# The first attention's carry in a bank of its own, its causal mask as a product, and norms moved to POOL

## The edit

Four parts. (1) The carry of A has its row sums computed from the exponentials of the early block (64 rows, 64 keys) by `first_sum` one step before the back, its products in bank pB, and its stages beside those of the values; in steps with A in the back, expert products 0, 1 and 3 use pA and product 2 uses pB. The transpose of the output is placed ahead of the second half of the scores. (2) The causal mask of A's scores is added by a product of identity and mask ahead of the scores, so DVE takes the maxima straight from PSUM, without the add into `sc`. (3) ACT copies the early block of A's scores from PSUM into `Pq`, which POOL then shifts by the maxima. (4) The last operation of every layer norm is on POOL, directly behind the power, instead of on DVE.

```diff
+def bank_of_product(i, p, x):
+    v = slot_at(i, p - 3)
+    return (0, 0, 1, 0)[x] if v and v[0] == "A" else x % 2
...
 # PE, scores
+                    if st == "A":
+                        pe.matmul(bank_of("S", k, j)[:].rearrange("p (g c) -> p g c", g=NQ), ident_bf[:],
+                                  causal_bf[:].unsqueeze(1).to_broadcast([128, NQ, 128]),
+                                  start=True, stop=False, skip_group_check=True)
...
-                                         splitT[r0:r0 + 24, u % 2, 1, g, 0:m], start=True, stop=True)
+                                         splitT[r0:r0 + 24, u % 2, 1, g, 0:m], start=st != "A", stop=True,
+                                         skip_group_check=True)
...
 # PE, back_pcs; back_pcs_T, back_kv, back_lin and their readers likewise go from pO to pB
-                pe.wait_ge(s_first_exp, n * NB + (b + 1))
-                pe.wait_ge(s_yo, k + 1)
+                expert_bank_free(pe, "C", n, b)
-                        last = pe.matmul(pO[32 * j:32 * j + 32, 0:SEG], carry_block(g, j), Pq[:, b % 2, j, g, :],
+                        last = pe.matmul(pB[32 * j:32 * j + 32, 0:SEG], carry_block(g, j), Pq[:, b % 2, j, g, :],
...
 # PE, expert_products
-                if x < 2 and gate:
-                    reach(pe, s_h, n * NC + c - 1)
...
-                bank, hi, lo = (pA, pB)[x % 2], w1h if gate else v1h, w1l if gate else v1l
+                what = "G" if gate else "V"
+                expert_bank_free(pe, what, n, c)
+                bank, hi, lo = expert_bank(what, n, c), w1h if gate else v1h, w1l if gate else v1l
...
 # PE, step
                 if g: scores_split(g)
+                if v: back_pcs(v)
                 expert_products(i, p, 0)
                 if v: values(v)
+                if v: back_pcs_T(v)
                 expert_products(i, p, 1)
                 if g: scores(g, 0)
                 if v: back_oT(v)
+                if v: back_kv(v)
                 if h: queries_T(h, g)
                 misc_product(i, p, 0)
+                if f: front_xT(f, g, h)
+                if v: back_lin(v)
                 if gates: expert_products(i, p, 2)
                 else: expert_out_product(expert_out(i, p, 0))
-                if f: front_xT(f, g, h)
                 if early: back_yT(v)
-                if v: back_pcs(v)
...
                 if early: back_out(v)
-                if v: back_pcs_T(v)
+                elif v: back_yT(v)
...
                 if g: scores(g, 1)
-                if v: back_kv(v)
                 misc_product(i, p, 1)
+                if v and not early: back_out(v)
                 expert_out_product(expert_out(i, p, 1))
-                if v: back_lin(v)
                 if h: scores_T(h, 1)
-                if v and not early: back_yT(v)
                 misc_product(i, p, 2)
-                if v and not early: back_out(v)
...
 # ACT, in a step behind queries_T (half 0) and behind the second misc product (half 1)
+            def early_block(slot, half):
+                for j in (2 * half, 2 * half + 1):
+                    act.wait_ge(s_masked, 4 * k + (j + 1))
+                    reach(act, s_pcsT, n * NB + b - 1)
+                    act.activation(Pq[0:SEG, b % 2, j, :, :],
+                                   bank_of("S", k, j)[0:SEG, :].rearrange("p (g c) -> p g c", g=NQ)[:, :, 0:SEG],
+                                   ACT.Copy).then_inc(s_early, 1)
...
 # POOL
-            def back_rstd(slot):
+            def back_norm(slot):
...
+                pool.tensor_scalar(dst_of[st][:, b, :], res[:, u % 2, :], mv[:, u % 2, 0:1], rstd[:, u % 2:u % 2 + 1],
+                                   ALU.subtract, ALU.mult).then_inc(s_ln[st], 1)
...
-            def group_rstd(s, n):
+            def group_norm(s, n, src, dst):
...
+                for b in range(NB):
+                    pool.tensor_scalar(dst[:, b, :], src[:, b, :], gmv[s][:, b, 0:1], grs[s][:, b:b + 1],
+                                       ALU.subtract, ALU.mult).then_inc(s_gln[s], 1)
...
 # DVE, scores
+                    if st == "A":
+                        dve.tensor_reduce(smax[:, u % 2, j, :], bank_of("S", k, j)[:].rearrange("p (g c) -> p g c", g=NQ),
+                                          AX.X, ALU.max).then_inc(s_masked, 1)
+                        continue
...
 # DVE, behind the front projection and the residual of a step, for slot h
+            def first_sum(slot):
+                dve.wait_ge(s_first_exp, na + 1)
+                dve.tensor_reduce(zq[:, 0], Pq[0:SEG, b % 2], AX.X, ALU.add).then_inc(s_zq, 1)
+                dve.reciprocal(zq[:, 1], zq[:, 0]).then_inc(s_zq, 1)
+                dve.tensor_tensor(carry_diagonal(), zq[:, 1].rearrange("p j g -> p g j"),
+                                  decay[:].rearrange("p (g j) -> p g j", g=NQ), ALU.mult).then_inc(s_rl, 1)
```

More of the change, by code:

```diff
@@ L88, in expert_out, with expert_bank_uses @@
     return (n, c) if 0 <= n < NG else None
+def bank_of_product(i, p, x):
+    v = slot_at(i, p - 3)
+    return (0, 0, 1, 0)[x] if v and v[0] == "A" else x % 2
+def expert_bank_uses():
+    uses = []
+    for i, p in PROGRAM:
+        v = slot_at(i, p - 3)
+        uses += [(1, "C", v[2], v[1])] if v and v[0] == "A" else []
+        n, r = expert_step(i, p)
+        if n is not None:
+            uses += [(bank_of_product(i, p, x), "V" if r % 2 else "G", n, 4 * (r // 2) + x) for x in range(4)]
+    return uses
 PROGRAM = [(i, p) for i in range(LAST + 1) for p in range(STEPS if i < LAST else TAIL)]
@@ L116 @@
 SLOTS = [slot for i, p in PROGRAM if (slot := slot_at(i, p))]
+EXPERT_USES = expert_bank_uses()
+EXPERT_BANK = {use[1:]: use[0] for use in EXPERT_USES}
+BEFORE = {use[1:]: next((u[1:] for u in EXPERT_USES[:at][::-1] if u[0] == use[0]), None)
+          for at, use in enumerate(EXPERT_USES)}
 E_END = {n: max(k for st, b, m, k, u in SLOTS if (st, m) == ("E", n)) for n in range(NG)}
@@ L266, in decoder @@
         s_splitT, s_splitT_ev = sem("s_splitT"), sem("s_splitT_ev")
-        s_score, s_masked, s_max, s_piece, s_back, s_rest, s_shift = (sem(n) for n in (
-            "s_score", "s_masked", "s_max", "s_piece", "s_back", "s_rest", "s_shift"))
+        s_score, s_masked, s_early, s_max, s_piece, s_back, s_rest, s_shift = (sem(n) for n in (
+            "s_score", "s_masked", "s_early", "s_max", "s_piece", "s_back", "s_rest", "s_shift"))
         s_qT2, s_qT2_ev = sem("s_qT2"), sem("s_qT2_ev")
@@ L275, in decoder @@
         s_rz, s_rzt, s_yo = sem("s_rz"), sem("s_rzt"), sem("s_yo")
-        s_rl, s_pcs, s_vp, s_kv, s_kvm, s_lin, s_lin_ev = (sem(n) for n in (
-            "s_rl", "s_pcs", "s_vp", "s_kv", "s_kvm", "s_lin", "s_lin_ev"))
+        s_zq, s_rl, s_pcs, s_vp, s_kv, s_kvm, s_rsum, s_lin, s_lin_ev, s_ylin = (sem(n) for n in (
+            "s_zq", "s_rl", "s_pcs", "s_vp", "s_kv", "s_kvm", "s_rsum", "s_lin", "s_lin_ev", "s_ylin"))
         s_y = sem("s_y")
@@ L325, in bank_free, with expert_bank, expert_bank_free @@
                     eng.wait_ge(s_ddve, DDVE * n + {2: 1, 3: 3, 5: 7, 6: 8, 7: 9, 9: 13, 10: 14, 11: 18}[part])
+        def expert_bank(what, n, c):
+            return (pA, pB)[EXPERT_BANK[what, n, c]]
+        def expert_bank_free(eng, what, n, c):
+            if BEFORE[what, n, c] is None:
+                return
+            what, n, c = BEFORE[what, n, c]
+            if what == "G":
+                eng.wait_ge(s_gelu, n * NC + (c + 1))
+            elif what == "V":
+                eng.wait_ge(s_h, n * NC + (c + 1))
+            else:
+                eng.wait_ge(s_ylin, n * NB + (c + 1))
         def heads(t):
@@ L576, in back_pcs_T @@
                 pe.wait_ge(s_pcsT_ev, n * NB + (b + 1))
-                pe.transpose(pO[0:SEG, 128:256], pcsT[:], ident[:]).then_inc(s_pcs, 1)
+                pe.transpose(pB[0:SEG, 128:256], pcsT[:], ident[:]).then_inc(s_pcs, 1)
             def back_kv(slot):
@@ L837, in exp @@
                                    ACT.Exp).then_inc(s_exp, 1)
+            def early_block(slot, half):
+                st, b, n, k, u = slot
+                if st != "A":
+                    return
+                for j in (2 * half, 2 * half + 1):
[4 more added lines that the diff above has]
+                                   ACT.Copy).then_inc(s_early, 1)
             def first_exp(slot):
@@ L852, in back_pcs @@
                 act.wait_ge(s_pcsT, n * NB + (b + 1))
-                act.activation(pcsT[:], pO[:, 0:SEG], ACT.Copy).then_inc(s_pcsT_ev, 1)
+                act.activation(pcsT[:], pB[:, 0:SEG], ACT.Copy).then_inc(s_pcsT_ev, 1)
             def back_oT(slot):
@@ L884, in expert_gelu @@
                 reach(act, s_h, n * NC + c - 3)
-                act.activation(G[0:m, c % 4, :], (pA, pB)[x % 2][0:m, :], ACT.Gelu).then_inc(s_gelu, 1)
+                act.activation(G[0:m, c % 4, :], expert_bank("G", n, c)[0:m, :], ACT.Gelu).then_inc(s_gelu, 1)
             def agent_xT(misc):
@@ L926, in step @@
                 if h: queries_T(h)
```

(60 more changed lines are left out.)

100 lines of the change are left out of this document (47 added, 53 removed).

## What the kernel has to compute

```python
# first attention: H=16 heads of Dh=8, r=2 segments of seg=64
scores = jnp.where(causal, q @ k.T / sqrt(Dh), -inf)
att = softmax(scores);  out_t = att @ v
awc = att.reshape(b, H, r, seg, L) * exp(index_decays)
pcs = awc.sum(axis=-2)                      # column sums of each segment
# carry: segment 1 gets the column sums of segment 0
w = outs / (outs.sum(-1) + 1e-5)
kv = einsum('bhrs,bshd,bshe->brhde', w, k, v)
out_lin = einsum('brlhd,brhde->bhrle', qc, kv)
y = (tw * out_t + (1 - tw) * out_lin) @ Wc.T
...
x = layernorm(x + attn0(x))                 # A
x = layernorm(x + cross0(x, ctx))           # B, 120 keys, masked
x = layernorm(x + experts(x))               # C: 8 experts, top 2, gelu(x w1) * (x v1) @ w2
x = layernorm(x + agent(x))                 # D
x = layernorm(x + cross1(x, ctx, mask))     # E
x = layernorm(x + fp8_linear(x))            # F
```

## Baseline

| | |
|---|---|
| time, median of 3 runs (lowest to highest) | 1652.83 us (1650.24 to 1653.17) |
| the profiled execution's own time | 1655.71 us |
| its span | 1653.9 us |
| busy: PE / DVE / ACT / POOL | 81% / 64% / 47% / 41% |
| mean granted clock of PE | 0.888 of full speed |
| chain that ended last | PE 29%, issue 16%, DVE 14%, POOL 10%, ACT 5% |
| maxima of A's scores (DVE, L1202, 128x1024) | 64 times, 77.9 us |
| A's early block less its maxima (POOL, L1002, 64x1024) | 32 times, 60.7 us |
| POOL waiting for a variance before its power (L1025) | 537.9 us |

### One profiled run, no edit

The page is one execution under the profiler, slowest core; times in us unless marked ns, Lnnn a source line. Parts: engine busy times, 40 slices in busy tenths (PEclk is TensorE's granted clock), DMA queues, the critical chain, the costliest instruction groups (busy, mean ns, idle before and its releaser), DMA issues.

```text
span 1653.9 us, 35568 instructions
## 1 busy us (share of the span) xinstructions
PE 1333.9 (81%) x13578; PEld 911.4 (55%) x13578; DVE 1050.6 (64%) x2600; ACT 779.4 (47%) x1431; POOL 671.7 (41%) x1211
## 2 busy tenths in 40 slices
PE   3775778888898888978898888988898988988464
PEld 1453446555665565645565565655665566656342
DVE  3453557466667667676776677776776686666453
ACT  2332445554465444644556445644556446535131
POOL 3423333245434543455333544355244453353531
PEclk9655789999999899998999799989999799999565
DMA  5000000100000000100000000100000000001000
GB/s 134 2 28 22 7 2 14 31 1 2 14 13 20 1 15 8 31 1 2 14 20 19 2 14 13 26 2 1 21 20 12 2 1 12 22 7 25 0 8 7
DMA packets 43289, 24.63 MB, mean 15 GB/s; under 512 B 23408, under 2 KB 42992, under 8 KB 43120
## 3 DMA queue, kind: packets, MB, share of 16 engines
q1 hardware_dynamic: 40704, 21.43, 4.9%
q10 hardware_dynamic: 2416, 0.91, 0.2%
HBM read 20.24 MB, written 2.10 MB: 14 GB/s over the span
## 4 chain that ended last, share of the span: by engine, by line
PE 29%; issue 16%; DVE 14%; POOL 10%; ACT 5%; DVEq 0%; POOLq 0%; ACTq 0%
DVE sc L1192 4%; PE pY L635 4%; PE pR L532 3%; PE pR L486 2%; POOL Pq L1002 2%; ACT P L835 2%; PE pO L545 1%; DVE smax L1202 1%; PE pR L673 1%; PE pA L661 1%; PE pO L554 1%; PE pB L661 1%; POOL split L964 1%; PE pA L662 1%; PE pA L663 1%
## 5 line engine op out<-in xcount | busy, mean ns | idle before, releaser
L835 ACT ACTIVATE P<-pR 120x512 f32<-120x512 f32 (+1 forms) x384 | 208.4, 595 | 270.9 <-PE pR L532 269.7
L1025 POOL TENSOR_TENSOR rstd<-ve,half 128x1 f32<-128x1 f32 x96 | 54.6, 568 | 537.9 <-DVE ve L1279 537.9
L1202 DVE TENSOR_REDUCE smax<-sc 128x8 f32<-128x960 f32 (+1 forms) x192 | 225.0, 1172 | 3.2 <-issue 0.3
L635 PE MATMUL pY<-w,ffn_buf 128*128 128x128 f32 (+1 forms) x1536 | 217.4, 286 | 8.5 <-DVE ffn_buf L1355 6.4
L1192 DVE TENSOR_TENSOR sc<-pR,mask 128x480 f32<-128x480 f32 x256 | 155.6, 649 | 92.6 <-issue 36.3
L635 PEld LDWEIGHTS pY<-w,ffn_buf 128*128 128x128 f32 (+1 forms) x1536 | 191.1, 195 | 18.2 <-issue 9.3
L964 POOL TENSOR_SCALAR split<-qk 128x128 f16<-128x128 f32 (+1 forms) x288 | 89.2, 334 | 221.6 <-ACT vaug L810 141.2
L820 ACT ACTIVATE splitT<-pM 128x1024 f16<-128x1024 f16 x96 | 98.5, 1026 | 79.4 <-PE pM L472 79.2
L1192 DVE TENSOR_TENSOR sc<-pR,causal 128x512 f32<-128x512 f32 x128 | 82.2, 683 | 81.9 <-POOL Pq L1002 45.6
L545 PE MATMUL pO<-P,vaug 120*32 120x128 f32 (+1 forms) x3072 | 118.3, 301 | 9.9 <-ACT P L835 8.6
L545 PEld LDWEIGHTS pO<-P,vaug 120*32 120x32 f32 (+1 forms) x3072 | 88.0, 120 | 52.2 <-issue 34.7
(11 more groups left out here) (260 smaller groups left out, 2982.4 us busy)
## 6 DMA issues: line engine op xcount, KB each, us to landing
mask_twice<-in_mask SPq DMA_DIRECT2D x32, 120.0 KB, 3.0
x0T<-in_xT SPq DMA_DIRECT2D x8, 256.0 KB, 2.9
x<-in_x SPq DMA_DIRECT2D x8, 256.0 KB, 3.3
out<-yout SPq DMA_DIRECT2D x8, 256.0 KB, 2.3
ctxBT<-in_ctxT SPq DMA_DIRECT2D x8, 240.0 KB, 2.8
ctxET<-in_ctxT SPq DMA_DIRECT2D x8, 240.0 KB, 2.7
mask<-in_mask SPq DMA_DIRECT2D x8, 240.0 KB, 3.0
ffn_buf<-in_w SPq DMA_DIRECT2D x1, 1408.0 KB, 7.9
```

The source lines that it names most:

```text
L635: last = pe.matmul(pY[:, 128 * b:128 * b + 128], Hh[0:m, c % 4, 128 * b:128 * b + 128], w2[0:m, e, q, :], start=(q == 0 and b == 0), stop= ...
L835: act.activation(P[0:mw(st), j, :, :], bank_of("T", k, j)[0:mw(st), :].rearrange("p (g c) -> p g c", g=NQ), ACT.Exp).then_inc(s_exp, 1)
L1202: dve.tensor_reduce(smax[:, u % 2, js, :], sc[:, js, :, 0:mw(st)], AX.X, ALU.max).then_inc(s_max, 1)
```

## Measured

Change in run time: +5.2%.

The changed kernel took 1738.58 us (1736.58 to 1740.51) against 1653.0 us for the kernel before (1650.24 to 1653.29) in the same set of runs: a ratio of 1.0522, with a 95% interval of 1.0502 to 1.0542. It is 85.6 us slower.

The account below looks back on a forecast made before the run. PE was taken to bound the cross-attention steps, the serial chain through bank pO those with a first-attention slot in its back stage. The sum 112 - 30 + 5 - 15, about 72 us less, gave 1581 us, range 1520 to 1640.

Parts of the forecast that it names:

- 5 us of gain: Layer norms moved to POOL, which has idle time: earlier results and a freer DVE were to gain about 5 us.
- 15 us of cost on norms and early copies together: Order of work on ACT and POOL: early copies and norms were to cost about 15 us.
- The carry's 112 us: Taking the carry's chain out of bank pO: 3.5 us gained in each of 32 slots, 112 us.
- the 10.1 us between the output yo and its transpose: Steps with A in the back: the serial chain through pO was said to set their 20.0 us length; about 5 go.
- 3.5 us net from each of 32 steps: Steps with A in the back: about 5 us gained, about 1.5 us given back, leaving 3.5 us each.
- a new row sum: The carry's own row sum on DVE, said to take back some of the DVE adds' saving; no size given.
- 30 us as exposed: 128 mask products of 0.47 us on PE, about 60 us, half counted as lengthening steps that PE bounds.
- The 1.5 us per step set down for the shared bank pA: Three of four expert products share pA and wait for GELU or DVE: about 1.5 us come back per step.
- The way to the other side: Shared pA and early copies stall PE over 3.5 us in 32 steps, mask products exposed: about 1680 us; slower 0.11.

## Looking back

### Why the prediction was wrong

The prediction was 1581 us, in a range of 1520 to 1640; the measured time is 1738.6 us, 85.6 us more than before instead of 72 less. In what follows a step is one pass of every engine through its list, with one new slot at the front; its length is read between two copies of the split operands on ACT, and twelve steps make a round.

**The main cause is the norms on POOL.** The prediction gave them 5 us of gain, because POOL had idle time (537.9 us of waiting before the power alone), and put 15 us of cost on norms and early copies together. With the norms alone moved back to DVE, the changed kernel took 1682.1 us instead of 1738.6; with the norms alone moved to POOL, the kernel before went from 1655.6 to 1769.7 us. The step that failed is the reading of an idle share as room. POOL is idle until the variance comes, and then its short list (power, split of the next slot's operands) is on the way into the next step; 0.80 us put between the two lengthened one step of the kernel before from 11.6 to 13.2 us and the next from 12.4 to 13.3 us, and four norms in a row ahead of the shift of the scores lengthened another by 4.8 us. Behind the longer waits PE's clock fell in places, too (0.63 instead of 0.38 us for the same product), which adds to the loss by an amount that was not separated. With the slots' norms on POOL behind the split and the groups' on DVE, seven steps of the round kept their old length within 0.09 us, at the same 0.80 us per norm, so there it is the place in the list that costs; the kernel as a whole took 1683.4 us, still 27 us more than the one before, nearly all of it in the steps with A in the back.

The Trainium skill ("GPSIMD Engine Reference", section 4.1) gives elementwise work on a tile to VectorE and calls GPSIMD about two times slower for operations with two inputs, but "roughly line-rate" for those with one. Here the norm, one tensor input of 128x128 and two scalars per partition, took 0.80 us on POOL and 0.34 us on DVE in the median (0.34 to 0.49 us in the means of the six kinds), so at this size the trace does not bear out the second half.

**The transpose of the next slot's input was not seen.** The diff moves it ahead of an expert output on PE; the prediction did not mention it. Moved back alone it gave 22.6 us (1716.0 us), moved back in the kernel that had its norms on DVE 35.2 us (1682.1 to 1646.9). It waits for ACT's copy of the queries, which the expert output had covered, and PE's list is in order: the groups of this transpose show 42 us of PE's idle time before the 64 of them, against 11 us in the kernel before:

```profile
L442 PE MATMUL pM<-ident,xd 128*128 128x128 f32 x32 | 10.5, 328 | 8.1 <-DVE xd L1307 5.6 <-issue 1.5
L442 PE MATMUL pM<-ident,xa 128*128 128x128 f32 x32 | 9.8, 306 | 3.1 <-issue 2.9
```

Together the two parts account for more than the whole slowdown: with both back the kernel took 1646.9 us, 9 us less than the one before. Added up from the kernel before (1655.6 us beside these runs): 9 less for the carry, the mask product and the early copies, 35 more for the transpose, 57 more for the norms, 1738.6 us.

**The carry's 112 us were not there.** The prediction read the 10.1 us between the output yo and its transpose as a chain that sets the length of a step with A in the back. It expected about 5 of them to go and 3.5 us net from each of 32 steps. The chain did shorten by nearly that much: the mean of this distance over the 32 slots of A, taken from the timelines, was 10.2 us before, 6.0 us in the changed kernel and 6.3 us with the carry moved alone. What failed is the next step, that the length of the step follows. The four steps of a round with A in the back were together 0.9 us shorter in the changed kernel and 1.7 us with the carry moved alone, and that kernel (norms, input transpose and mask as before) took 1648.6 us, 8 us less than the one before. Its profiled execution is 7.0 us shorter (1653.9 to 1646.9 us) with a first round 11.9 us shorter, so the later rounds together lost about 5 us. Two things stand in place of the step that failed. First, the carry needs a new row sum; with it left out, that kernel went from 1648.6 to 1618.6 us, so it took back 30 of 38 us (1657.3 to 1618.6 us). The prediction named this cost but gave it no number. The row sum stood ahead of the scores on DVE, and a step without any carry in its back grew from 12.8 to 14.3 us. Second, the 10.1 us were mostly not idle time of PE. The stretch of that step in the kernel before (us, busy us of each engine, granted clock of PE, DMA):

```profile
917.31:937.29 19.98, 18.13 (x170) 11.19 (x169) 14.99 (x37) 6.44 (x13) 12.34 (x16) 0.76 0.01 2
```

and without the row sum, with the carry out of pO, the same place of the round:

```profile
888.35:906.90 18.55, 16.46 (x169) 10.51 (x167) 14.69 (x38) 6.20 (x14) 12.55 (x17) 0.82 0.00 1
```

PE was busy for 18.1 of 20.0 us, at a granted clock of 0.76 of full speed, a mean of stretches at 2.4 and at 1.2 GHz, and for 16.5 of 18.6 us after. It had other work between the links of the chain. Where it had less of it, in the first round without expert products, the same move took 11.9 us off 114.0 with the row sum and 16.5 without; and in the one step whose slots ahead of it were not of A, 3 us (18.3 to 15.1). What holds the three other steps with A in the back near 20 us was not isolated.

**The mask product cost nothing that shows.** The prediction took 128 products of 0.47 us, by the row of the product that already adds the mask to A's transposed scores in the kernel before, counted 30 us as exposed, and put the early copies into the 15 us for ACT's and POOL's order. The new products took 0.41 us each, 41.8 us of PE's busy time in all, since neighbours overlap. With the norms and the input transpose as before, the kernel took 1646.9 us (1640.3 to 1652.8) with mask products and early copies and 1648.6 us (1642.5 to 1648.8) without: no difference that shows, where the prediction had 30 us and more. Whether the products were hidden or paid for by the adds that DVE no longer does was not separated. The 1.5 us per step set down for the shared bank pA were not measured by themselves.

The way to the other side that the prediction named (shared pA and early copies that stall PE, mask products fully exposed, about 1680 us) was not the one: shared bank, early copies and mask products were all still in the kernel of 1646.9 us.

### What to carry to other kernels

An engine's idle time is room only for work that can stand behind its urgent work: look for what releases it after the wait and who waits for that, and put the moved operation behind it in the list. When the order of an in-order engine's list changes, ask of each operation which wait it carries and what work used to cover that wait; a transpose of 0.3 us, moved up by one place, made PE wait 0.7 us here. Before a chain's length is counted as a gain, read how busy the bounding engine is between its links: here PE was busy for 90% of such a step, the chain lost 4 us, and four steps together lost 1.7 us at most with the row sum in place.

### What the runs showed of the hardware

Norms on DVE took longer beside certain operations on POOL. In the changed kernel with its norms back on DVE the mean of A's norm was 0.61 us, in the kernel before 0.34 us. The timeline of the kernel that had the input transpose back as well:

```profile
906.88 1.90 POOL L1059 TENSOR_TENSOR Pq<-Pq,smax 64x1024 f32<-64x1024 f32 x1
...
907.08 1.78 DVE L1372 TENSOR_SCALAR xa<-res,mv,rstd 128x128 f32<-128x128 f32 x1
```

The DVE operation, which starts 0.2 us after POOL's, ends 0.08 us after it, though the same operation takes 0.34 us elsewhere; neither of them touches the other's data. It is a pattern: of the 192 norms on DVE in this kernel 29 took over 0.45 us, and 27 of these ended 0.08 or 0.09 us after an operation of POOL that ran when they started. In the kernel before it is 15 of 17. The Trainium skill ("SBUF — State Buffer", section "SBUF: two separate sides") says that GpSimd shares a pair of SBUF ports with those VectorE operations that run in a two-port mode or read two inputs from SBUF, and that whichever starts first holds the pair for its whole instruction. By that rule this wait is what one would see, and the trace agrees, if the norm runs in such a mode; which mode it ran in no run shows. How much of the time of these kernels it makes was not measured.
